# Page-limited gather waits, repacked expert steps and two gathers between the last scatters in a two-layer attention and mixture-of-experts kernel

### Which function is being tuned?

```python
def ffn(x, expert_sel, keys, values):            # 64 experts, top 4 of them
    xf = x.reshape(-1, 128)                      # 4096 tokens
    sel = sigmoid(xf @ expert_sel.T)
    sel_val, sel_idx = top_k(sel, 4)
    gates = zeros((4096, 64)).at[arange(4096)[:, None], sel_idx].set(sel_val)
    h = einsum('nd,kde->nke', xf, keys)          # keys   64 x 128 x 128
    scores = relu(h) * gates[:, :, None]
    return einsum('nke,kev->nv', scores, values) # values 64 x 128 x 128

x = x + causal_attention_16_heads(layernorm(x))
x = x + ffn(layernorm(x))                        # layer 0 of the experts
x = x + banded_attention(layernorm(x))           # one head, band of 64
x = x + ffn(layernorm(x))                        # layer 1 of the experts
```

### What was edited?

- A gather waits only for the result groups that its batch can lie in (`groups_holding`: 20, 24, 28 and 32 of 32 for the four batches of a half), and reads that part of the array.
- The steps of (layer 0, half 1) at the attention's iterations -1, 0 and 1 go from 18, 14 and 2 to 13, 14 and 7.
- The steps of (layer 1, half 0) at iterations 6, 7 and 8 go from 7, 9 and 11, with 7 left behind the loop, to 17, 14 and 3, with none left.
- The gathers of layer 1's batches 0 and 1 stand behind the scatters of batches 5 and 6.
- In layer 0, ScalarE scales the rows of batches 6 and 7 in fewer, larger portions, those of batch 7 into a buffer of their own; POOL does a memset after each of the last scatters.

```diff
-BESIDE = {(0, 1): {-1: (10,) + 8 * (1,) + 5 * (0,), 0: PLACES * (1,), 1: 2 * (1,) + 12 * (0,)},
-          (1, 0): {6: (0, 0, 0, 0, 0, 0, 1, 1, 1, 1, 1, 1, 1, 0), 7: (1, 0, 1, 1, 0, 1, 1, 1, 1, 0, 1, 0, 1, 0),
-                   8: (1, 1, 1, 1, 1, 1, 0, 1, 0, 1, 1, 1, 0, 1)}}
+BESIDE = {(0, 1): {-1: (3, 0, 0, 1, 1, 0) + 8 * (1,), 0: PLACES * (1,), 1: 7 * (1, 0)},
+          (1, 0): {6: 5 * (0,) + 8 * (2,) + (1,), 7: PLACES * (1,), 8: 3 * (1,) + 11 * (0,)}}
+GATHERS_AMONG = {5: 0, 6: 1}
...
+def groups_holding(b):
+
+    most = (T * TOPK * (b % HALF + 1) + NE * (P - 1)) // P
+    return (most + G - 1) // G
...
 def transfer_order():
...
             out.append(("scatter", 1, late))
+        if late in GATHERS_AMONG:
+            out.append(("gather", 1, GATHERS_AMONG[late]))
         if 1 < b < B - 3:
             out.append(("gather", 0, far))
-    return out + [("gather", 1, b) for b in range(B)]
+    return out + [("gather", 1, b) for b in range(B) if b not in GATHERS_AMONG.values()]
...
-            return xs_b[:, b % 2] if layer else xs_a
+            return xs_b[:, b % 2] if layer or b == B - 1 else xs_a
...
+        def scaled_in(it, k):
+
+            soon = {(B - 2, 4): (0, 2), (B - 2, 5): (2, 6), (B - 2, 6): (6, 11), (B - 2, 7): (11, 16),
+                    (B - 1, 2): (0, 5), (B - 1, 3): (5, 10), (B - 1, 4): (10, 16)}
+            if (it - 2, k) in soon:
+                return it - 2, range(*soon[it - 2, k])
+            b, c = scatter_chunk(it, k + 1)
+            return b, range(2 * c, 2 * c + 2) if 0 <= b < B - 2 else ()
...
             def gather(layer, b):

-                if b % HALF == 0:
-                    for u in range(U):
-                        pool.wait_ge(y_sent[u], 16 * uses(group_number(layer, b // HALF, GROUPS), u))
+                for u in range(U):
+                    pool.wait_ge(y_sent[u], 16 * uses(group_number(layer, b // HALF, groups_holding(b)), u))
...
-                        rows, index = result_d[layer][b // HALF][:, :], bass.IndirectOffsetOnAxis(dest[:, at:at + 1], 0)
+                        rows, index = result_d[layer][b // HALF][0:G * P * groups_holding(b), :], bass.IndirectOffsetOnAxis(dest[:, at:at + 1], 0)
...
                     for n in (2 * c, 2 * c + 1):
                         scatter(0, b, n)
+                        if it >= B + 1:
+                            rest()
...
+                if late in GATHERS_AMONG:
+                    gather(1, GATHERS_AMONG[late])
                 if 1 < b < B - 3:
                     gather(0, far)
             for b in range(B):
-                gather(1, b)
+                if b not in GATHERS_AMONG.values():
+                    gather(1, b)
```

More of the change, by code:

```diff
@@ L913, in scale @@
                     t, c = n // TOPK, n % TOPK
-                    if (layer, b) in ((0, 0), (1, 0), (1, 1)):
-                        if layer and n == 0:
+                    if (layer, b) in ((0, B - 1), (1, 0)):
+                        if n == 0:
                             act.wait_ge(pv_done, 4 * B)
-                    else:
-                        act.wait_ge(landed[n % LANES], landed_count("scatter", layer, b - 1 - layer) - 16 * (TT - 1 - t))
+                    elif (layer, b) != (0, 0):
+                        last = ("scatter", 0, B - 1) if (layer, b) == (1, 1) else ("scatter", layer, b - 1 - layer)
+                        act.wait_ge(landed[n % LANES], landed_count(*last) - 16 * (TT - 1 - t))
                     nc.scalar.activation(rows[:, n, :], xn[:, t, :], ACT.Copy,
@@ L1018, in _ @@
                         nc.scalar.copy(yt2[:, :], misc).then_inc(misc_free, 1)
-                b, c = scatter_chunk(it, k + 1)
-                if 0 <= b < B:
-                    if c == 0:
+                b, some = scaled_in(it, k)
+                if some:
+                    if some[0] == 0:
                         act.wait_ge(top_seq, 12 * b + 12)
                         act.wait_ge(xn1_done, TT * b + TT)
-                    scale(0, b, (2 * c, 2 * c + 1))
+                    scale(0, b, some)
                 for s in early_steps(it, k):
```

### Where does the old version spend its time?

One profiled execution on the slowest core, in us unless ns is written; L12 is line 12 of the kernel. 1 busy time (PEld: TensorE's weight loads), 2 busy tenths in 40 slices (PEclk: granted clock), 3 DMA queues, 4 the chain that ended last, 5 costly groups with the idle time before them and its releaser, 6 DMA issues.

```text
span 1238.1 us, 22534 instructions
## 1 busy us (share of the span) xinstructions
PE 822.6 (66%) x7290; PEld 598.7 (48%) x7290; DVE 732.7 (59%) x2057; ACT 560.0 (45%) x1505; POOL 859.8 (69%) x908
## 2 busy tenths in 40 slices
PE   1889988888688767797998554444358774992000
PEld 0444444443344326797887443342258774992000
DVE  3777997788978425663657874465246772661111
ACT  1177666666566642474555432132116552661000
POOL 6245657878767584336788888788756478888776
PEclk8689999898989876998999877666568887996555
DMA  6866543333271333686987322122235565995222
GB/s 176 271 207 208 192 156 118 89 92 102 73 230 57 89 89 96 168 232 180 244 184 159 48 45 38 45 39 43 45 117 148 156 177 151 232 269 133 61 68 64
DMA packets 226259, 163.82 MB, mean 132 GB/s; under 512 B 15968, under 2 KB 213600, under 8 KB 226144
## 3 DMA queue, kind: packets, MB, share of 16 engines
q1 hardware_dynamic: 185696, 112.00, 31.7%
q0 software_dynamic: 36096, 33.59, 13.7%
q10 hardware_dynamic: 4352, 16.78, 3.6%
HBM read 78.94 MB, written 83.36 MB: 131 GB/s over the span
## 4 chain that ended last, share of the span: by engine, by line
POOL 32%; PE 25%; issue 17%; DVE 11%; DMA 7%; ACT 4%; another core or an unknown queue 2%; SPq 2%; POOLq 0%; DVEq 0%; ACTq 0%
POOL x_res L1711 14%; POOL sorted_rows L1694 7%; DMA x_res<-result_rows,dest 6%; PE ps L653 4%; PE ps L752 4%; PE ps L761 3%; PE ps L612 3%; POOL v_aug L1713 3%; POOL x_scaled L1713 2%; PE ps L741 2%; ACT arena L953 2%; POOL arena L1744 2%; SPq L472 1%; PE ps L700 1%
## 5 line engine op out<-in xcount | busy, mean ns | idle before, releaser
L1711 POOL DMA_INDIRECT x_res<-result_rows,dest x176 | 275.0, 1563 | 58.1 <-issue 48.8
L953 ACT ACTIVATE arena<-ps 128x512 f32<-128x512 f32 x320 | 182.8, 599 | 86.4 <-PE ps L585 82.7
L1694 POOL DMA_INDIRECT sorted_rows<-x_scaled,dest x128 | 126.6, 989 | 78.2 <-ACT x_scaled L919 42.6
L1694 POOL DMA_INDIRECT sorted_rows<-v_aug,dest x128 | 124.2, 970 | 68.4 <-issue 30.7
L1377 DVE COPY arena<-ps 128x512 f32<-128x512 f32 x128 | 88.2, 689 | 132.8 <-PE ps L741 87.5
L752 PE MATMUL ps<-arena 128*128 128x128 f32 x1024 | 146.5, 289 | 11.2 <-DVE arena L1377 8.0
L612 PE MATMUL ps<-arena 64*128 64x128 bf16 (+3 forms) x576 | 130.1, 305 | 35.4 <-DMA arena<-k_parts 18.0
L1178 DVE TENSOR_REDUCE row_max<-ps 128x1 f32<-128x512 f32 (+1 forms) x192 | 127.1, 682 | 37.9 <-PE ps L632 35.9
L761 PE MATMUL ps<-arena 128*128 x1024 | 140.3, 282 | 2.7 <-ACT arena L942 2.7
L942 ACT COPY arena<-ps 128x512 f32<-128x512 f32 x128 | 74.8, 584 | 148.4 <-PE ps L761 117.1
L752 PEld LDWEIGHTS ps<-arena 128*128 128x128 f32 x1024 | 133.3, 203 | 16.3 <-DVE arena L1377 9.5
(11 more groups left out here) (207 smaller groups left out, 1629.5 us busy)
## 6 DMA issues: line engine op xcount, KB each, us to landing
arena<-sorted_rows SPq DMA_DIRECT2D x128, 256.0 KB
result_rows<-arena SPq DMA_DIRECT2D x128, 256.0 KB
sorted_rows<-arena ACTq DMA_DIRECT2D x16, 1024.0 KB, 4.5
arena<-q_parts SPq DMA_DIRECT2D x16, 512.0 KB, 3.9
arena<-k_parts SPq DMA_DIRECT2D x16, 512.0 KB, 5.2
q_parts<-parts SPq DMA_DIRECT2D x52, 128.0 KB, 3.2
k_parts<-parts SPq DMA_DIRECT2D x50, 128.0 KB, 3.2
x_res<-result_rows,dest POOLq DMA_INDIRECT x176
```

The source lines that it names most:

```text
L953: nc.scalar.activation(prob[:, grp % 2, pr % 2, PROB_AT[u]:PROB_AT[u] + T], ps[:, v % 2, :], ACT.Exp, scale=SCALE_A).then_inc(exp_done, 1)
L1694: g.indirect_dma_start(sorted_d[b // HALF][:, :], bass.IndirectOffsetOnAxis(dest[:, 16 * b + n:16 * b + n + 1], 0), scaled_rows(layer, b)[ ...
L1711: g.indirect_dma_start(x[:, TT * b + t, :], None, rows, index, compute_op=ALU.add).then_inc(lane, 16)
```

### How fast was the old version?

| what | value |
|---|---|
| device time, median of 3 runs | 1252.83 us (1244.99 to 1254.9) |
| profiled execution, device time | 1246.2 us |
| its span | 1238.1 us |
| granted TensorE clock, mean | 0.816 |
| PE / DVE / ACT / POOL busy | 66% / 59% / 45% / 69% |
| chain that ended last, POOL / PE / issue / DVE / DMA | 32% / 25% / 17% / 11% / 7% |
| gathers into x, L1711, 176 of them | 275.0 us busy, 1563 ns each |
| scatters of layer 1, L1694, 128 of them | 124.2 us busy, 970 ns each |

### Faster or slower?

The kernel now needs 4.2% more time.

The changed kernel takes 1306.73 us (median of 10 runs, 1290.77 to 1311.93) against 1252.63 us before (median of 10): 1.0417 times, 95% interval 1.0378 to 1.0456. It is slower by 54 us, where no change (1254 us, range 1228 to 1276) was forecast.

A forecast was written before the change was run, and what follows sets the result against it. POOL's queue was taken to set the end: 48 us saved behind the last scatter, against 40 and 13 later, sum +5, and zero to +3 from earlier parts; likeliest 1254 us, no change, range 1228 to 1276.

The forecast's parts named there:

- slow case: Layer 1: iteration 6 hides none of its added steps and the first scatter comes 8 us late as well, 1275 us.

The follow-up runs named there:

- a third run: Changed kernel with no gathers among the last scatters (layer 1's batches 0 and 1 go back behind all scatters); 1288.69 us, ratio 1.0306 to the kernel before.

### Why was the prediction wrong?

The outcome (1306.7 us, 54 us slower, 1.0417 times) has one main cause and two smaller ones. (An expert step moves one group of rows through TensorE; a plain gather is one that does not add into x; POOL is GpSimd.)

**Main cause: plain gathers issued back to back hold up the expert steps that now run beside them.** Before, POOL reached its plain gathers when the last half's steps were done. In the changed kernel the last half starts 80 us later and the gathers of two batches are already done, so POOL starts plain gathers after 30 us of the half (batch 3's, whose rows lie in the half before), and the shorter waits let those of batches 4 and 5 follow before the steps are over. While it issues them every 1.25 us, TensorE was busy 9.67 of 20 us, where beside gathers into x, 1.85 us apart, it was busy 20.00 of 20, and while POOL waited between two batches 18.00 of 18. The steps of the last half took 122 us in place of 74. With a memset after each of 32 plain gathers, so that they start 1.8 us apart, and nothing else changed, the steps took 73 us again and the kernel 1277.7 us: 29 of the 54 us. In three other variants with plain gathers back to back beside them the steps took 115 to 126 us. DMA bandwidth was not the limit, as the faster kernel moved 276 GB/s in the stretch in which the slower moved 118.

The rest is a start of batch 5's scatter that came 38 us later. With the five steps more in iteration 1 taken back it came 20 us sooner (955.4), with the ten more in iteration 6 taken back (and no gathers among the last scatters, which come later) 21 sooner (954.6); each alone left it some 17 later than before (937.8).

Point by point, each step of the prediction first:

- *What stays behind the last scatter takes 147 us in place of 195, 48 saved.* This step failed. It priced a step at 2.7 us and the plain gathers at 1.31 us each, each measured while the other did not run, and took them to run together at no cost. Measured: 177 us, 18 saved. The shorter waits worked as meant (batch 4's gather started after 20 of the 32 groups), but the groups came late, and POOL waited 22 us for them; and the gather of batch 6 waited another 12 us, because its buffer is free only when VectorE has added batch 3, which stands behind all steps in VectorE's queue. The prediction had left that wait out.
- *Three scatters and two gathers in a row take 145 us in place of 105, 40 later.* Right: 146.7. Without the gathers among the scatters the kernel took 1288.7 us, 18 less by the medians, so the move is a net loss while the gathers that follow run without pauses. With the move and pauses after 32 plain gathers it took 1277.7 us, 11 less than without the move, where no plain gather meets a step: without the hold-up the move pays.
- *Ten more steps in iteration 6 cost 13 us, half of their 27 hidden.* Undersized: they cost 21 to 28. From the first loads of the half's rows to batch 5's scatter it took 36.2 us before; with the ten steps more and the attention's lead kept, 63.4 and 64.7 us in two runs, so that nothing of the 27 was hidden, as the prediction had named in its slow case; with the lead lost, 59.3 us without the ten and 80.6 with them. These are single traces, and a third run that had won back most of the lead took 74.7. There was little time to hide them in: the half's first rows were loaded from 895 us on, but until 923 batch 4's scatter ran without pauses, and from 910 to 920 VectorE was busy 0.06 us. Whether the missing pauses cause this standstill as well was tried, and the times did not settle it.
- *Five more steps in iteration 1 may delay the first scatter of layer 1, zero to 3 us net.* This step failed in its object. That scatter came 6 us earlier, as POOL's queue did. The steps cost on the other side: the attention's iteration 2 no longer ran ahead of the scatter but under it, and took 46 us in place of 27. The attention then stayed 36 to 42 us behind its old course. POOL's own lateness at batch 4 was only 3 us (903.3 for 900.5), but in iteration 6 the first expert step came 25 us after its rows' loads had begun (920.4 for 895.3); before it came after 3. With the old places of these steps alone, iteration 2 took 27 us, batch 5's scatter came 20 us earlier and the kernel took 1292.1 us. With pauses in batch 0's scatter alone the lead came back too, but the pauses made the half's rows complete 8 us later, and the time stayed at 1302.7 us, which can't be told from the change's.
- *Layer 0's last scatters end 6 us sooner.* Right: POOL's first gather started at 570.65 us in place of 576.46. It was lost at batch 4, where POOL then waited 9 us for its targets.

That the hold-up comes with the pace of the DMAs, and not with scatters or gathers as such, rests on two pairs: the rank matmuls of one iteration (small ones that count out the rows' places in the sorted array) took 17 us under a scatter with 1.3 us between its DMAs and 1.8 us under the same scatter with a memset between them; the last half's steps took 122 and 73 us under plain gathers without and with memsets. What in the chip is short during the hold-up stays open: the trace names no releaser ("issue", "remote"). The Trainium skill ("Runtime: NRT & Kernel Launch", section "Instruction fetch mechanics") says that each sequencer fetches its instructions through a DMA queue of its own and calls the cost of crossing a block "mostly hidden". In the 17 us in which the rank matmuls crept, 0.7 to 2.1 us apart, the trace has a single packet of an instruction queue, so their pauses are not one such fetch each; whether fetching has a part in the hold-up no run shows.

### What carries over to other kernels?

Before you move a stream of indirect DMAs beside other work, look in the trace for a stretch where the two already run together, and take the price of both from there: durations measured apart left out the 48 us that the steps took longer here. If engines creep with "issue" as the only cause while GpSimd issues DMAs back to back, try a short instruction between the DMAs; here that cost GpSimd 0.5 us each and won back 29 us. Where one pipeline keeps just ahead of another, a few us of delay can cost it the whole lead, so ask of every added piece of work what it will then run under.

### What did the runs show of the hardware?

- Plain indirect DMAs of 128 rows of 512 bytes from GpSimd, 1.25 to 1.3 us apart, slowed TensorE, VectorE and ScalarE together, scatters and gathers alike (TensorE 9.67 of 20 us busy beside gathers, rank matmuls 17 us in place of 1.8 beside a scatter). At 1.8 us apart no slowing is seen (TensorE 20.00 of 20 us busy).
- The hold-up lags behind the DMAs: it set in 7 to 8 us after the first plain gather (1152.9 us; TensorE without a gap until 1160) and outlasted a scatter by some 9 us (742 to 751), under gathers into x.
- Beside gathers that add into x, 1.85 us apart, the last half's steps took 73 to 74 us, and TensorE was busy 20.00 of 20 us.
- The same part of the program did not always meet the hold-up. In iteration 4 of the changed kernel the rank matmuls began 5.9 us after the start of batch 2's scatter and took 11 us; in two variants, whose edits act later, they were over 5.4 and 6.8 us after it and took 1.8. The targets of batch 3 were ready at 862 us there and at 842 in the two.
